# A fused AdaLN attention and mixture-of-experts block: six pairs of attention outputs sent through DRAM, and the expert chosen from the logits

**Profiler page.** One profiled execution on the slowest core, in us unless ns is written; L12 is line 12 of the kernel. 1 busy time (PEld: TensorE's weight loads), 2 busy tenths in 40 slices (PEclk: granted clock), 3 DMA queues, 4 the chain that ended last, 5 costly groups with the idle time before them and its releaser, 6 DMA issues.

```text
span 308.1 us, 4760 instructions
## 1 busy us (share of the span) xinstructions
PE 291.3 (95%) x1735; PEld 152.4 (49%) x1735; DVE 219.6 (71%) x361; ACT 166.8 (54%) x327; POOL 99.6 (32%) x118
## 2 busy tenths in 40 slices
PE   7999999999999999999999999999979999999990
PEld 3544233333333343333343333354446789999980
DVE  7688889999989999899899999726785132322321
ACT  1134257787777887788877788776503212111200
POOL 6229600757348996000000000001017722222331
PEclk9999999999999999999999999999999999999998
DMA  7833630266994425825524530445123286011100
GB/s 207 311 81 109 196 82 27 71 153 256 308 258 157 153 72 199 269 61 182 164 71 146 189 120 24 136 176 181 58 68 104 88 244 222 27 33 34 34 31 29
DMA packets 25776, 41.05 MB, mean 133 GB/s; under 512 B 3669, under 2 KB 17269, under 8 KB 25626
## 3 DMA queue, kind: packets, MB, share of 16 engines
q1 hardware_dynamic: 23194, 32.75, 33.0%
q0 software_dynamic: 2560, 8.01, 8.4%
HBM read 29.85 MB, written 10.26 MB: 130 GB/s over the span
## 4 chain that ended last, share of the span: by engine, by line
PE 82%; DVE 9%; issue 2%; ACT 2%; DMA 2%; POOL 1%; SPq 0%; DVEq 0%; POOLq 0%; ACTq 0%
PE bank L1217 19%; PE bank L1245 18%; PE max_pair L1204 10%; PE max_pair L1490 9%; PE bank L1505 9%; DVE sb_negmax L838 4%; PE bank L1103 2%; PE max_pair L1072 2%; DMA sb_experts<-wmod_in 2%; PE bank L1447 1%; PE max_pair L1266 1%; PE bank L1126 1%; ACT sb_probs L709 1%; PE max_pair L1252 1%; DVE sb_stats L780 1%
## 5 line engine op out<-in xcount | busy, mean ns | idle before, releaser
L838 DVE TENSOR_REDUCE sb_negmax<-max_pair 128x2 f32<-128x1024 f32 x128 | 151.1, 1220 | 13.5 <-PE max_pair L1204 13.3
L709 ACT ACTIVATE sb_probs<-bank 128x512 f32<-128x512 f32 x250 | 130.2, 604 | 25.8 <-PE bank L1217 25.8
L1217 PE MATMUL bank<-sb_qx,sb_kx 64*128 64x512 f32 x250 | 85.2, 464 | 1.0 <-ACT sb_probs L709 0.9
L1245 PE MATMUL bank<-sb_probs,sb_vx 128*18 128x512 f32 x512 | 67.4, 598 | 0.7 <-ACT sb_probs L709 0.3
L1217 PEld LDWEIGHTS bank<-sb_qx,sb_kx 64*128 64x128 f32 x250 | 34.7, 184 | 63.8 <-ACT sb_probs L709 56.0
L1204 PE MATMUL max_pair<-sb_kx,sb_qx 62*128 62x512 f32 x256 | 57.2, 432 | 0.9 <-DVE sb_negmax L838 0.7
L564 POOL TENSOR_TENSOR sb_rstd<-sb_rstd,sb_minus_half 128x2 f32<-128x2 f32 x4 | 2.8, 712 | 106.2 <-DVE sb_rstd L979 106.2
L1204 PEld LDWEIGHTS max_pair<-sb_kx,sb_qx 62*128 62x128 f32 x256 | 24.9, 185 | 16.9 <-issue 6.8
L746 ACT ACTIVATE sb_late<-max_pair 128x512 f32<-128x512 f32 x16 | 9.6, 597 | 41.4 <-PE max_pair L1490 41.4
L1490 PE MATMUL max_pair<-sb_attn,sb_experts 128*128 128x128 f32 x256 | 29.8, 275 | 0.6 <-DVE sb_attn L1026 0.6
L1490 PEld LDWEIGHTS max_pair<-sb_attn,sb_experts 128*128 128x128 f32 x256 | 29.5, 192 | 1.0 <-issue 0.7
(11 more groups left out here) (186 smaller groups left out, 259.8 us busy)
## 6 DMA issues: line engine op xcount, KB each, us to landing
sb_experts<-w_in SPq DMA_DIRECT2D x16, 1024.0 KB, 5.1
sb_qx<-qx_scratch SPq DMA_DIRECT2D x30, 128.0 KB, 2.4
qx_scratch<-sb_experts POOLq DMA_DIRECT2D x2, 1024.0 KB, 4.9
sb_kx<-kx_scratch SPq DMA_DIRECT2D x30, 64.0 KB, 2.0
qx_scratch<-sb_experts POOLq DMA_DIRECT2D x3, 512.0 KB, 4.3
routed_scratch<-sb_experts POOLq DMA_DIRECT2D x1, 1040.0 KB, 6.5
sb_probs<-routed_scratch SPq DMA_DIRECT2D x8, 130.0 KB, 2.2
sb_x<-x_in SPq DMA_DIRECT2D x2, 512.0 KB, 4.6
```

Source lines behind the costliest of these rows:

```text
L709: nc.scalar.activation(probs[:, j % 2, i, :], tile_bank[n][:], ACT.Exp, scale=SCALE).then_inc(tile_taken, 1)
L838: nc.vector.tensor_reduce(negmax[:, g % 2, :, i, j], max_pair[n % 2][:], AX_X, ALU.max, negate=True).then_inc(slot_taken, 1)
L1217: nc.tensor.matmul(tile_bank[n][:], kx[rows_h, g % SLOTS, j * P:(j + 1) * P].bitcast(F32R), qx[rows_h, g % SLOTS, i // HALVES, :].bitcast( ...
L1245: last = nc.tensor.matmul(o_bank[32 * i:32 * i + WIDE, :], vx[:, at:at + WIDE], probs[:, j % 2, i, :], start=(j == 0 and g % 2 == 0), stop ...
```

**Timings so far.**

| | before |
|---|---|
| time, median of 3 runs | 310.39 us (309.79 to 310.66) |
| time of the profiled execution | 309.86 us |
| its span in the trace | 308.1 us |
| granted TensorE clock, mean | 0.995 |
| TensorE busy (products) | 291.3 us, 95% |
| VectorE busy | 219.6 us, 71% |
| ScalarE busy | 166.8 us, 54% |
| GpSimd busy | 99.6 us, 32% |

**Computes.**

```python
h = layernorm(x) * (1 + ca) + sa
x = x + ga * attention(h)           # rotary q and k, 4 query heads for each key head, softmax, Wo
h = layernorm(x) * (1 + cb) + sb
gates = softmax(h @ w_gate); expert = argmax(gates)   # top-1
place = cumsum(onehot) - onehot     # rows past the expert's capacity of S / E are dropped
y = gate * (gelu(h[picked] @ w1[e]) @ w2[e])          # for each expert
x = x + gb * y
```

**Patch.** For the pairs 0 to 5 (SENT is 6) the transposes, the division and the later transposes back are taken out. The copied bank is written to DRAM by SyncE; the denominators come back as 128 x 32 words, VectorE takes their reciprocals, these go to DRAM and come back repeated over the rows of their heads; GpSimd multiplies them with the outputs, read back as rows. The steps of one pair are spread over the later groups. The expert is found from the logits less their maximum by one fused compare and product, ahead of the exponentials, and the gate's weight is worked out afterwards. The second batch's sums with the product of Wo go by row tile, two of them on TensorE with the identity, and the picks are made by VectorE, by tile for the second batch. A Gelu on a small tile is put ahead of the experts.

```diff
+    SENT = NG // 2 - 2
+    o_dram = nc.dram_tensor("o_scratch", (SENT, P, T), F32, kind="Internal").ap()
+    rec_dram = nc.dram_tensor("rec_scratch", (SENT, 2 * G, T), F32, kind="Internal").ap()
+        X1_BANK = {TB: 4, TB + 1: 5, TB + 2: 1, TB + 3: 6}
+        o_rows, rec_rows = (attn[:, k].rearrange("p q t -> p (q t)") for k in range(2))
+        den = attn[:, 2, 0, 0:2 * G * T // P]
...
+            def send_out(pair):
+
+                sp.wait_ge(o_saved, pair + 1)
+                sp.dma_start(o_dram[pair], osb[:]).then_inc(o_out, 16)
+
+            def bring_out(pair):
+
+                half = P // 2 * (pair % 2)
+                by_row = o_dram[pair].rearrange("(i r) t -> i r t", r=P // G)[:, 0:WIDE].rearrange(
+                    "i (e r) t -> e i r t", e=2)
+                sp.wait_ge(o_out, 16 * (pair + 1))
+                for e in range(2):
+                    sp.dma_start(den[e * P // 2:(e + 1) * P // 2, :],
+                                 by_row[e, :, HD].rearrange("i (c t) -> i c t", c=P // G // 2)).then_inc(den_in, 16)
+                if pair >= 2:
+                    sp.wait_ge(aT_by_pool, pair - 1)
+                for e in range(2):
+                    sp.dma_start(o_rows[half + e * G * HD:half + (e + 1) * G * HD],
+                                 by_row[e, :, 0:HD]).then_inc(o_in[pair % 2], 16)
+
+            def repeat_rec(pair):
+
+                sp.wait_ge(rec_done, pair + 1)
+                sp.dma_start(rec_dram[pair].rearrange("h t -> (h t)").rearrange("(p t) -> p t", p=P),
+                             den[:]).then_inc(rec_out, 16)
+
+            def bring_rec(pair):
+
+                half = P // 2 * (pair % 2)
+                sp.wait_ge(rec_out, 16 * (pair + 1))
+                sp.dma_start(rec_rows[half:half + P // 2], rec_dram[pair].unsqueeze(1).to_broadcast(
+                    [2 * G, HD, T])).then_inc(o_in[pair % 2], 16)
+
             FIRST_WEIGHTS = NG - 2 * (E - 1)
 
             def period(g):
...
                     load_shift(g + 1)
                 if g == HKV:
                     sp.wait_ge(qx_by_pool[5], 16)
+                pair = (g - 2) // 2
+                if g % 2 == 0 and 0 < pair <= SENT:
+                    repeat_rec(pair - 1)
+                if g == 3 or (g % 2 == 0 and 0 < pair < SENT):
+                    send_out(pair)
+                if g % 2 == 0 and 0 < pair <= SENT:
+                    bring_rec(pair - 1)
                 if g < B_TILES:
                     turn_words(g)
                 n = g - FIRST_WEIGHTS
...
                         sp.dma_start(chunk.rearrange("p (t d) -> p t d", t=FT), w2_v[n // 2]).then_inc(w_in[1], 16)
                     else:
                         sp.dma_start(chunk.rearrange("p (c f) -> p c f", c=DC), w1_v[n // 2]).then_inc(w_in[0], 16)
+                if g % 2 and 0 <= pair < SENT:
+                    bring_out(pair)
 
             period(0)
             sp.wait_ge(rows_copied, 3)
...
+            def scale_out(pair):
+
+                half = slice(P // 2 * (pair % 2), P // 2 * (pair % 2 + 1))
+                pool.wait_ge(o_in[pair % 2], 48 * (pair // 2 + 1))
+                nc.gpsimd.tensor_tensor(attnT[pair // 2][half], o_rows[half], rec_rows[half],
+                                        ALU.mult).then_inc(aT_by_pool, 1)
+                pool.wait_ge(aT_by_pool, pair + 1)
+
             pool.wait_ge(rows_in, 16)
             pool.wait_ge(vo_bias_in, 16)
             sign = ga_bo[:].rearrange("p b d -> p (b d)")
...
                 link(nc.gpsimd.tensor_tensor(gate, gate, sign, ALU.mult))
                 link(nc.gpsimd.tensor_scalar(gate, gate, GATE_MIN, None, ALU.max))
                 link(nc.gpsimd.tensor_tensor(gate, gate, sign, ALU.mult))
+            scale_out(0)
             pool.wait_ge(wo_in, 32)
             for b in range(B):
                 nc.gpsimd.tensor_tensor(wo_ga[:, b], wo_sb[:], rows[:, 0, b].unsqueeze(1).to_broadcast([P, DC, D]),
...
 
             pool.dma_start(routed_dram.rearrange("(p e) d -> p e d", p=P),
                            zeros_row[:].unsqueeze(1).to_broadcast([P, E, D + TAGS])).then_inc(routed_zero, 16)
+            for pair in range(1, SENT):
+                scale_out(pair)
 
             for k in range(NT // 2):
 
...
             def save_o(pair):
 
                 act.wait_ge(pv_done, 2 * TB * (pair + 1))
+                if 0 < pair <= SENT:
+                    act.wait_ge(o_out, 16 * pair)
                 nc.scalar.copy(osb[:], o_bank[:]).then_inc(o_saved, 1)
 
             for g in range(NG):
...
             for k in range(2):
                 nc.scalar.copy(h2[:, TB + 2 * k:TB + 2 * k + 2, :],
                                bank[6 + k][:].rearrange("p (t d) -> p t d", t=2)).then_inc(h2_back, 1)
+            nc.scalar.activation(c_exp[:], cT[:], ACT.Gelu_apprx_tanh)
             act.wait_ge(first_done, 1)
             nc.scalar.copy(routedT[:, 1, 0:CAP], bank[5][:, 0:CAP]).then_inc(first_by_act, 1)
             for e in range(E):
...
                             take_max(*maxima_of(g, j), i)
                     if j == 0 and g + 1 < NG:
                         split_max(g + 1)
-                    if j == 1 and g > 0 and g % 2 == 0:
-                        norm(g // 2 - 1, max_pair[slot_no_of["out", g // 2 - 1] % 2][:, 0, :])
+                    if j == 1 and g == 2 * (SENT + 1):
+                        norm(SENT, max_pair[slot_no_of["out", SENT] % 2][:, 0, :])
+                    if j == 1 and g % 2 == 0 and 0 < g // 2 - 1 <= SENT:
+                        dve.wait_ge(den_in, 32 * (g // 2 - 1))
+                        nc.vector.reciprocal(den[:], den[:]).then_inc(rec_done, 1)
 
             for g in range(NG - 1):
                 period(g)
 
 
-            def residual(k, from_banks):
+            def residual(k, from_bank):
 
                 dve.wait_ge(wo_done, k + 1)
                 if k == 0:
                     dve.wait_ge(xg_done, NT)
-                n = 2 // len(from_banks)
-                for i, from_bank in enumerate(from_banks):
-                    ts = slice(2 * k + i, 2 * k + i + n)
-                    y = bank[from_bank][:, 0:n * D].rearrange("p (t d) -> p t d", t=n)
-                    last = nc.vector.tensor_tensor(xres[:, ts, :], xres[:, ts, :], y, ALU.add)
-                last.then_inc(x1_done, 1)
+                ts = slice(2 * k, 2 * k + 2)
+                nc.vector.tensor_tensor(xres[:, ts, :], xres[:, ts, :],
+                                        bank[from_bank][:].rearrange("p (t d) -> p t d", t=2), ALU.add).then_inc(x1_done, 1)
                 dve.wait_ge(x1_done, k + 1)
+
+            def residual_of_tile(t):
+
+                dve.wait_ge(wo_done, 2 + t - TB + 1)
+                return nc.vector.tensor_tensor(xres[:, t, :], xres[:, t, :], bank[X1_BANK[t]][:, 0:D], ALU.add)
 
             def modulate_rows(b):
                 ts = slice(b * TB, (b + 1) * TB)
...
-            def start_gates(b):
-                gates, tops, top = of_batch(b)[0:3]
+                return [gate_e[:, ts], is_top[:, ts], gate_x[:, ts]] + [g_one[:, k, ts] for k in range(7)]
+
+            def choose(b):
+                gates, tops, _, top, _, best, _, number, _, _ = of_batch(b)
+                ts = slice(b * TB, (b + 1) * TB)
                 logits = bank[2][:, 0:P].rearrange("p (t e) -> p t e", t=TB)[:, :, 0:E]
                 dve.wait_ge(logits_done, b + 1)
                 link(nc.vector.tensor_reduce(top, logits, AX_X, ALU.max))
                 nc.vector.tensor_tensor(gates, logits, over_e(top), ALU.subtract).then_inc(gate_sub, 1)
-
-            def choose(b):
-                gates, tops, top, total, best, place, number, over, gate = of_batch(b)
+                dve.wait_ge(gate_sub, b + 1)
+                nc.vector.scalar_tensor_tensor(out=tops, in0=gates, scalar=0.0, in1=expert_no[:, ts],
+                                               op0=ALU.is_equal, op1=ALU.mult).then_inc(expert_marked, 1)
+                dve.wait_ge(expert_marked, b + 1)
+                link(nc.vector.tensor_reduce(best, tops, AX_X, ALU.max))
+                nc.vector.tensor_tensor(onehot[:, ts], tops, over_e(best), ALU.is_equal).then_inc(onehot_done, 1)
+                link(nc.vector.tensor_scalar(number, best, -float(CAP), float(E * CAP), ALU.mult, ALU.add))
+
+            def weigh(b):
+                _, _, exps, top, total, _, _, _, _, gate = of_batch(b)
                 dve.wait_ge(gate_exp, b + 1)
-                nc.vector.tensor_reduce(total, gates, AX_X, ALU.add).then_inc(exps_taken, 1)
-                nc.vector.tensor_reduce(top, gates, AX_X, ALU.max).then_inc(exps_taken, 1)
+                nc.vector.tensor_reduce(total, exps, AX_X, ALU.add).then_inc(exps_taken, 1)
+                nc.vector.tensor_reduce(top, exps, AX_X, ALU.max).then_inc(exps_taken, 1)
                 dve.wait_ge(exps_taken, 2 * b + 2)
                 link(nc.vector.reciprocal(total, total))
```

(193 more changed lines are left out.)

7 lines of the change are left out of this document (4 added, 3 removed).

**Outcome.** Change in run time: -1.2%.

The kernel after takes 306.69 us (median of 4 runs, 306.42 to 307.56), the kernel before 310.52 us beside it (309.79 to 311.09): a ratio of 0.988 with a 95% interval of 0.9854 to 0.9905, 3.8 us less. The profiled execution after took 306.42 us, its span is 304.7 us, against 308.1 us before.

A forecast was written before the change was run, and what follows sets the result against it. The prediction took TensorE, busy 95% of the span, to set the pace through the attention groups. Gains of 3.7 + 0.7 + 1.1 = 5.5 us, less some 0.3 us, gave 305.2 us, range 303.3 to 307.8 us.

The forecast's parts named there:

- The transposes of one pair cost 0.61 us on the path, 3.7 us in six.: Attention groups, quarter that turns the shift: 3.43 us with an output, 2.82 us without; removing six pairs' transposes saves 3.7 us.
- VectorE's reciprocal collides with its maxima, 0.3 us.: Attention groups: VectorE keeps one reciprocal per pair, expected to fit; collisions with its maxima take some 0.3 us off the gain.
- The copies, the reads back and GpSimd's products have nearly a group of slack and should hide.: Attention groups: the new transfers and GpSimd products have nearly a group of slack at every handover, so should cost nothing.
- In the last two groups 0.7 us.: Three transposes of 0.66 us leave TensorE, but ScalarE's four exponentials then bound the quarter: about 0.7 of 2.0 us gained.
- After the last group 1.1 us; the shorter choice hardly counts.: Earlier first row tile and a residual sum off VectorE's chain give about 1.1 us; the shorter expert choice hardly any.
- The denominators late by 1.5 us in each group, 314 us.: Rival: denominators queue behind SyncE's 1 MB weight load, VectorE waits in six groups, 9 us lost; chance of slower 0.07.

**Why the prediction was right in its direction and 1.5 us too low.**

The main cause of the outcome: in six groups TensorE, which sets the pace there, no longer transposes a pair's output, and each became 0.49 us shorter (11.23 to 10.74 us) where nothing else was late, 2.9 us in six. It is shown by the run that put four transposes of a constant back on TensorE and nothing else: the quarter in which they stood went from 2.94 back to 3.43 us and the group to 11.22 us, the stretch of the groups was as long as before (153.4 us, 153.5 before, 151.6 after), and the kernel went from 306.7 to 308.1 us. In the traces the groups gained 1.9 us, as late transfers took back a part; another 1.4 us (0.9 and 0.5 us) was gained behind them, and no run takes that apart.

Point by point:

- *The transposes of one pair cost 0.61 us on the path, 3.7 us in six.* The mechanism held, the term was mis-sized: 0.49 us a pair, 2.9 us. The forecast took the quarter to fall to the 2.82 us of a group without an output, and so put the whole difference of two quarters down to the transposes. It holds two things. The transposes took 0.50 us in the trace before (156.88 to 157.38 us). The other 0.13 us is a wait that stayed: TensorE's products with the values write the bank of the pair's output and start 0.14 to 0.15 us behind the end of ScalarE's copy of it, 1.75 us into the quarter before and after, where a quarter without an output has them at 1.62 us. The quarter takes 2.94 us.
- *VectorE's reciprocal collides with its maxima, 0.3 us.* Not seen as a cost of its own: the reciprocal took 0.34 us and the groups where nothing was late stayed at 10.74 us. With a VectorE product of 0.71 us on average put beside it and nothing else changed, TensorE waited for the maxima in four of six cases, 1.3 us in all, and the kernel took 307.85 us: the room was small.
- *The copies, the reads back and GpSimd's products have nearly a group of slack and should hide.* This is the step that failed. They arrive in time themselves, but transfers with less slack did not: the shift (the row maxima of the next group, which its score products take in), copied in a group's second quarter and wanted at the next group's start, came late 3 and 4 times in the two traces of the kernel after, 1.6 and 1.5 us in all, where TensorE's score products waited for none before. At the start of group 8 the cause is known. GpSimd's 1 MB of zeros, 4.2 us ahead of the shift before (120.77 and 124.92 us), now went out 0.66 us ahead of it (122.54 and 123.20 us), since GpSimd has one more product in front and the groups come sooner. In four traces the wait on TensorE's row was 1.14 us at a lead of 0.66 us (the kernel after), 1.55 us at 1.1 us (with the VectorE product), 0.46 us at 2.2 us (the kernel after once more) and none at 2.5 us (with the transposes put back); with the zeros sent after the shift it was gone. What makes the shifts late in groups 3 to 5 is open. The worth of group 8's wait in time wasn't to be measured: with the zeros last the kernel took 306.84 us, and 306.96 us as it was.
- *Some delay of before went too, by luck.* Of the groups' 2.9 us less about 1.8 us that the late shifts cost them, 1.1 us would be left; 1.9 us was gained, as three groups between 91 and 125 us were 0.7 us longer before than others of their kind, with a wait of TensorE of 0.34 us for VectorE's maxima at 103.44 us, and the first trace after lacks this. Such waits are there again, 0.39 to 0.40 us near 96 and 104 us, in a second trace of the kernel after and in those with the transposes put back and with the zeros sent later.
- *In the last two groups 0.7 us.* Nearly so: from the last copy of a shift to the copy of the last output 19.67 us became 18.81 us: 0.9 us.
- *After the last group 1.1 us; the shorter choice hardly counts.* Up to VectorE's reading of the second counts 1.1 us came (17.21 us from the last output's copy before, 16.15 us after), and the count still stood behind the first batch's picks, with 1.8 us of filler behind it, as forecast. Up to the first expert 1.3 us was gained (21.64 us from that copy before, 20.33 us after). What was missed is the end of the stretch: with the picks early, the rows scattered to DRAM and read back end last. TensorE waited 0.78 us for the second expert's rows, and 0.5 us remained.
- *The denominators late by 1.5 us in each group, 314 us.* Did not come about: the trace after has no wait of VectorE for them.

The Trainium skill, "SBUF — State Buffer", section "Who interferes with whom", states that a cast of VectorE can enter a mode with two ports, and that then the one of VectorE and GpSimd that issues second is held for the whole instruction of the other. The traces agree: the cast of 128 x 16 words before the shift takes 0.17 us, but 1.00 us at 99.91 us in the kernel before and 1.30 us at 100.20 us in the run with the transposes put back, each beside a GpSimd product that began at 99.58 and at 100.17 us, and each ended within 0.05 us of that product's end. Timeline before:

```profile
99.58 1.30 POOL L538 TENSOR_TENSOR sb_mod_rows<-sb_mod_rows,sb_experts 128x512 f32<-128x512 f32 x1
...
99.91 1.00 DVE L850 CAST sb_negparts<-sb_negmax 128x16 fp32r<-128x16 f32 x1
```

TensorE's waits for the maxima at 103.44 us in the first of these traces and at 104.03 us in the other come soon after, so such casts are likely a source of the waits that come and go there; no run isolates it, and the wait near 96 us in the second trace of the kernel after has no long cast before it.

**What to carry to other kernels.**

Before pricing what an engine is relieved of by comparing two stretches, list everything by which they differ and price only what leaves: here 0.50 us of transposes, not the whole 0.61 us, since a wait of 0.13 us for ScalarE's copy stayed. When the pace of a loop changes, every large transfer that is issued by another engine's progress lands elsewhere against the small, urgent ones; look for the transfer with the least slack, and fix the order by a wait rather than by luck, but time it before believing in the gain. And a stage that is made to start 1.3 us sooner brings no more than the slowest of its inputs does.

**What the runs showed of the hardware that was not expected.**

Two transfers of 8 KB, issued 0.66 us behind 1 MB of another queue and with 1 MB of weights right behind them, let their reader go on only 6.4 us after their issue. Such waits differ from execution to execution: the same program waited 1.14 us for group 8's shift once and 0.46 us another time, with totals of 1.6 and 1.5 us. And a VectorE cast of 16 words a partition took up to 1.30 us instead of 0.17 us while GpSimd multiplied in SBUF; the new products of GpSimd, about 1.3 us each, do this as well (0.80 us at 186.91 us in the second trace of the kernel after), so that work moved to GpSimd isn't free for VectorE.
